# Adaptive-norm feed-forward, four batches on one core: reciprocal root with a Newton step, new order of the batches, output tiles finished on VectorE

**Trace summary.** How to read it: one execution, slowest core, us unless ns; L and a number is a source line. 1 busy time by engine, 2 the same in 40 slices (tenths; PEclk the granted TensorE clock), 3 DMA queues, 4 the chain that set the end, 5 groups by cost and what they waited for, 6 DMA issues and landing times.

```text
span 474.2 us, 5239 instructions
## 1 busy us (share of the span) xinstructions
PE 433.0 (91%) x1864; PEld 344.8 (73%) x1864; DVE 308.6 (65%) x410; ACT 247.0 (52%) x404; POOL 88.4 (19%) x136
## 2 busy tenths in 40 slices
PE   8999999999999949999996999899699989987981
PEld 7888878888888728877784777688477768855661
DVE  5768785953988762837468374747636564669666
ACT  6636535868856754468334355833526574143132
POOL 3340000300215000000263300027310003740011
PEclk9999999999999979999999899999889999988996
DMA  8655775652544200000006000000300000130002
GB/s 274 237 237 148 229 229 173 205 196 87 179 154 175 93 1 0 1 0 0 24 12 231 26 0 1 0 24 37 140 1 1 0 1 0 67 112 0 0 2 88
DMA packets 12846, 40.12 MB, mean 85 GB/s; under 512 B 2322, under 2 KB 2322, under 8 KB 11796
## 3 DMA queue, kind: packets, MB, share of 16 engines
q1 hardware_dynamic: 12820, 39.78, 24.3%
HBM read 34.53 MB, written 5.24 MB: 84 GB/s over the span
## 4 chain that ended last, share of the span: by engine, by line
PE 49%; ACT 20%; DVE 20%; issue 8%; POOL 3%; DVEq 0%; POOLq 0%
PE bank L1147 23%; PE bank L1217 10%; PE bank L1285 9%; DVE fold L1011 6%; DVE work L977 4%; ACT z_h L694 4%; DVE work L971 2%; ACT h_h L694 2%; DVE work L1033 2%; ACT L588 2%; ACT L712 2%; ACT fold L703 2%; DVE fold L1013 1%; DVE fold L1012 1%; PE bank L1134 1%
## 5 line engine op out<-in xcount | busy, mean ns | idle before, releaser
L1011 DVE RECIPROCAL fold<-fold 128x512 f32<-128x512 f32 x8 | 26.8, 3353 | 53.0 <-ACT fold L712 53.0
L1217 PE MATMUL bank<-x_h,mb_h 128*128 128x512 f32 x128 | 52.1, 407 | 6.6 <-ACT amp L588 5.0
L1285 PE MATMUL bank<-h_h,stage_h 128*128 128x512 f32 x128 | 53.1, 415 | 3.0 <-DVE h_l L999 3.0
L694 ACT ACTIVATE z_h<-work 128x512 fp32r<-128x512 f32 x32 | 20.1, 628 | 64.7 <-DVE work L971 36.3
L1217 PE MATMUL bank<-x_h,mb_l 128*128 128x512 f32 x128 | 51.5, 403 | 0.0
L1217 PE MATMUL bank<-x_l,mb_h 128*128 128x512 f32 x128 | 51.5, 402 | 0.0
L1285 PE MATMUL bank<-h_l,stage_h 128*128 128x512 f32 x128 | 51.0, 398 | 0.0
L1285 PE MATMUL bank<-h_h,stage_l 128*128 128x512 f32 x128 | 51.0, 398 | 0.0
L451 POOL TENSOR_TENSOR corr<-var,newton_a 128x2 f32<-128x2 f32 (+1 forms) x11 | 4.3, 390 | 202.6 <-DVE var L1018 202.0
L1217 PEld LDWEIGHTS bank<-x_h,mb_h 128*128 128x128 f32 x128 | 24.9, 195 | 14.4 <-ACT amp L588 6.3
L999 DVE TENSOR_TENSOR z_l<-work,z_h 128x512 fp32r<-128x512 f32 x32 | 24.9, 777 | 15.9 <-ACT z_h L694 14.6
(11 more groups left out here) (187 smaller groups left out, 1086.5 us busy)
## 6 DMA issues: line engine op xcount, KB each, us to landing
raw<-in_ent SPq DMA_DIRECT2D x24, 512.0 KB, 4.7
work<-in_ent SPq DMA_DIRECT2D x8, 512.0 KB, 4.5
raw<-in_xr SPq DMA_DIRECT2D x4, 1024.0 KB, 4.8
out<-raw SPq DMA_DIRECT2D x16, 256.0 KB, 2.5
raw<-in_path SPq DMA_DIRECT2D x6, 512.0 KB, 3.8
fold<-in_ap SPq DMA_DIRECT2D x8, 256.0 KB, 5.6
amp<-in_xt SPq DMA_DIRECT2D x2, 1024.0 KB, 5.2
path_t<-in_xt SPq DMA_DIRECT2D x2, 1024.0 KB, 5.8
```

The costliest lines, as they stand in the source:

```text
L694: nc.scalar.activation(feature_h[st + 1][:, m, :], work[:, m, :], ACT.Copy).then_inc(zhi, 1)
L1011: own.inc(nc.vector.reciprocal(tau_q, tau), dve)
L1217: nc.tensor.matmul(dst, a[:, k, c], v[:, k, :], start=k == 0 and n == 0, stop=False)
L1285: last = nc.tensor.matmul(dst, a, v, start=k == 0 and p == 0, stop=k == KT - 1 and p == 2)
```

**Old kernel.**

| what | value |
|---|---|
| median of 3 runs | 474.95 us (474.07 to 476.78) |
| the profiled execution's own time | 476.06 us |
| its span, mean granted clock | 474.2 us, 0.967 |
| TensorE matmuls, busy | 433.0 us (91%) |
| VectorE busy | 308.6 us (65%), 410 instructions |
| ScalarE busy | 247.0 us (52%), 404 instructions |
| GpSimd busy | 88.4 us (19%), 136 instructions |

**Task.**

```python
c = x @ W.T + scalings[idx] * ((x @ A[idx].T) @ Bm[idx].T)      # adapters of rank 16, one for each batch
amp = sigmoid(c @ amp_w + amp_b)
ph = tanh(c @ ph_w + ph_b) * pi
h = (cos(ph) + sin(ph)) * amp
for l in range(2):
    ent = (h @ ent_w[l] + ent_b[l]) @ ent_pw[l] + ent_pb[l]
    h = layer_norm(h + ent, ln3_g[l], ln3_b[l])
    t = [h @ path_w[l, p] + path_b[l, p] for p in range(2)]
    interf = sum(t[p] * (cos(phase[l, p]) + sin(phase[l, p])) for p in range(2))
    h = layer_norm(h + interf, ln4_g[l], ln4_b[l])
return x + h
```

**Patch.** The sum of squares' root becomes a reciprocal root on ScalarE, followed on VectorE by a Newton step of three operations instead of a reciprocal and two operations (the factor -0.5 sits in the bias column). The slices use three banks instead of two, and the low-rank product of batches 1 and 2 a bank of its own. In batch 0 the spreading of bias rows 2 and 3 moves behind the first fill. On VectorE the products x_low come before or between the features, and the output tile is finished in two VectorE operations (gain, then scale and residual), where before VectorE did scale and gain and GpSimd the addition.

```diff
-        Y_BANK, S_BANK, P_BANK, NORM_BANK = KT, 0, 1, 3
+        Y_BANK, S_BANKS, NORM_BANK = KT, 3, 3
...
+        def p_bank(b):
+
+            return bank[1 if b == 0 else 2]
...
                 if with_next:
                     token_scale(b, 2)
 
-                    for i in range(NT):
-                        pool.wait_ge(gained, b * NT + i + 1)
-                        nc.gpsimd.tensor_tensor(res[:, i, :], work[:, i, :], res[:, i, :],
-                                                ALU.add).then_inc(out_done, 1)
-
...
-                source = bank[S_BANK + s % 2] if source is None else source
+                source = bank[s % S_BANKS] if source is None else source
...
                     act.wait_ge(added, sums(b - 1, 2, 2 + n))
+                    act.wait_ge(sq_done, b * NT)
...
-                nc.scalar.activation(tau, bank[NORM_BANK][:, :], ACT.Sqrt).then_inc(tau_root, 1)
+                nc.scalar.activation(tau, bank[NORM_BANK][:, :], ACT.Abs_reciprocal_sqrt).then_inc(tau_root, 1)
...
                 if b == 0:
-                    bias_rows(2)
                     act.wait_ge(llo, KT)
...
                     feature_tile(b, 0, m)
-                    if b == 0 and m in (1, 2):
-                        stage_tile(2, m + 1)
-                if b == 0:
-                    bias_rows(3)
+                    if b == 0 and m == 1:
+                        stage_tile(2, 2)
+                    if b == 0 and m == 2:
+                        p_high(b + 1, p_bank(b))
+                        stage_tile(2, 3)
                 if with_next:
-                    p_high(b + 1, bank[P_BANK])
-                    if b == 0:
-                        last_rows()
+                    if b:
+                        p_high(b + 1, p_bank(b))
                     for s in FILL[0]:
                         next_gate(b, s)
+                        if b == 0:
+                            bias_rows(2 + s)
                 norm_root(b, 0)
...
                     for s in FILL[1]:
                         next_gate(b, s)
+                        if b == 0 and s == 2:
+                            last_rows()
...
-                                        0.5 / math.sqrt(D) if st else 1.0, None, ALU.mult).then_inc(col_set, 1)
+                                        -0.5 / math.sqrt(D) if st else 1.0, None, ALU.mult).then_inc(col_set, 1)
...
                 dve.wait_ge(tau_root, b * 2 + st + 1)
-                own.inc(nc.vector.reciprocal(tau_q, tau), dve)
-                own.inc(nc.vector.tensor_tensor(tau_q, bank[NORM_BANK][:, :], tau_q, ALU.mult), dve)
-                nc.vector.tensor_tensor(tau, tau, tau_q, ALU.add).then_inc(tau_done, 1)
+                own.inc(nc.vector.tensor_tensor(tau_q, bank[NORM_BANK][:, :], tau, ALU.mult), dve)
+                own.inc(nc.vector.tensor_tensor(tau, tau_q, tau, ALU.mult), dve)
+                nc.vector.scalar_tensor_tensor(tau, tau, -3.0, tau_q, ALU.add, ALU.mult).then_inc(tau_done, 1)
...
             def gain_out(b, i):
 
+                dve.wait_ge(sq_done, b * NT + i + 1)
+                nc.vector.tensor_tensor(work[:, i, :], work[:, i, :], gb[:, 0, :], ALU.mult).then_inc(gained, 1)
+
+            def finish_out(b, i):
+
                 n = 3 * NT + i
                 dve.wait_ge(r_done, b * 2 + i // 2 + 1)
-                nc.vector.scalar_tensor_tensor(work[:, i, :], work[:, i, :], rstd[:, n:n + 1], gb[:, 0, :],
-                                               ALU.mult, ALU.mult).then_inc(gained, 1)
+                dve.wait_ge(res_done, b * NT + i + 1)
+                dve.wait_ge(gained, b * NT + i + 1)
+                nc.vector.scalar_tensor_tensor(res[:, i, :], work[:, i, :], rstd[:, n:n + 1], res[:, i, :],
+                                               ALU.mult, ALU.add).then_inc(out_done, 1)
...
             def batch(b, with_next):
+                if b:
+                    gain_out(b - 1, 3)
+                if with_next and b:
+                    for k in range(KT):
+                        x_low(b + 1, k)
+                for m in range(KT):
+                    feature_out(b, 0, m)
+                    if b == 0 and m == 0:
+                        for k in range(KT):
+                            x_low(b + 1, k)
+                    if m > 1:
+                        square_add(b, 0, m - 1)
+                    z_low(b, 0, m)
+                    if b and m == 1:
+                        finish_out(b - 1, 2)
+                        finish_out(b - 1, 3)
+                    if b == 0 and m == 1:
+                        stage_tile(2, 2)
+                    if b == 0 and m == 2:
+                        p_low(b + 1, p_bank(b))
+                        stage_tile(2, 3)
+                square_add(b, 0, KT - 1)
+                if with_next and b:
+                    p_low(b + 1, p_bank(b))
                 if b == 0:
                     bias_centre(2)
-                if with_next:
-                    for k in range(KT):
-                        x_low(b + 1, k)
-                if b:
-                    gain_out(b - 1, 2)
-                    gain_out(b - 1, 3)
-                for m in range(KT):
-                    feature_tile(b, 0, m)
-                    if b == 0 and m in (1, 2):
-                        stage_tile(2, m + 1)
-                square_add(b, 0, KT - 1)
-                if b == 0:
                     bias_centre(3)
-                if with_next:
-                    p_low(b + 1, bank[P_BANK])
-                if b == 0:
-                    bias_columns(3)
-                    dve.wait_ge(col_set, 3)
                 norm_tau(b, 0)
                 for m in range(KT):
                     feature_tile(b, 1, m)
                 square_add(b, 1, KT - 1)
+                if b == 0:
+                    bias_columns(3)
+                    dve.wait_ge(col_set, 3)
                 norm_tau(b, 1)
...
                         token_out(b, i)
-                    gain_out(b, 0)
-                    gain_out(b, 1)
+                        gain_out(b, i - 1)
+                    finish_out(b, 0)
+                    finish_out(b, 1)
...
                 elif n == 2:
-                    pe.wait_ge(stage_done, STAGES * KT)
+                    pe.wait_ge(tau_done, 1)
...
                     else:
-                        pe.wait_ge(col_set, 3)
+                        pe.wait_ge(stage_done, STAGES * KT)
                 else:
                     pe.wait_ge(tau_done, b * 2 + st)
+                    pe.wait_ge(col_set, 3)
...
-                pe.wait_ge(s_act, (b + 1) * NSLICE + s - 1)
-                if b == 0 and s < 2:
+                if s >= S_BANKS:
+                    pe.wait_ge(s_act, (b + 1) * NSLICE + s - 2)
+                elif s < 2:
+                    pe.wait_ge(s_act, (b + 1) * NSLICE + s - 1)
+                if b == 0 and s < S_BANKS:
                     pe.wait_ge(stage_done, 3 * KT + 1 + s)
-                slice_product(b + 1, s, bank[S_BANK + s % 2][:, :])
+                if s == 1:
+                    pe.wait_ge(p_lo, b + 2)
+                slice_product(b + 1, s, bank[s % S_BANKS][:, :])
...
                             if b == 0:
-                                spread_bias(2)
                                 pe.wait_ge(stage_done, 3 * KT + 2)
-                            p_product(b + 1, bank[P_BANK])
+                            p_product(b + 1, p_bank(b))
                         for s in FILL[st]:
+                            if b == 0 and s in (2, 4):
+                                spread_bias(2 + s // 4)
                             next_slice(b, s)
-                            if b == 0 and s == 0:
-                                spread_bias(3)
                         norm_product(b, st)
```

**Outcome.** Change in run time: -7.1%.

The changed kernel took 441.54 us (median of 4 runs, 441.23 to 443.92), the kernel before 475.87 us (4 runs, 474.07 to 477.55) beside it. The ratio is 0.929, with a 95% interval from 0.924 to 0.934: 34.3 us faster. The forecast was 449 us, from 441 to 459.

A forecast was written before the change was run, and what follows sets the result against it. TensorE was taken to bound the four batches, with a serial ScalarE-VectorE-TensorE chain in the last. 9 + 4.5 + 5.8 + 2.5 + 5.2 = 27 us, taken as 26 for new waits, gave 449 us, 8 in 10 between 441 and 459.

The forecast's parts named there:

- the root counts in batch 3 alone: Last batch: shorter operations save 2.6 us in each of two serial root chains, 5.2 us together; slices hide earlier ones.
- the wait in batch 0: Batch 0: nearly all of TensorE's 7.6 us wait at bias row 2 goes, plus about 1.5 us: about 9 us.
- the finishing of the output: VectorE's new order readies the low half 2.9 us earlier, 5.8 us over two batches; last batch comes about 2.5 us forward.
- the third bank: Slices in three batches: it removes nearly whole TensorE's 5.0 us wait for the sigmoid that frees a bank: 4.5 us.
- The way to a slower kernel: Reordered streams and more VectorE operations delay every batch's first features by 3 us or more: about 480 us, slower 0.03.

**Why the prediction was right, and where its steps were wrong.**

The forecast was 449 us (441 to 459), a gain of 26 us; measured was 441.54 us against 475.87, a gain of 34.3 us. Direction and range held, the range only just: the forecast gain was 8 us short. One step was wrong, that the root counts in batch 3 alone, and the sum had three more terms of the wrong size: the wait in batch 0 measured less than forecast, the finishing of the output more, and the third bank nothing. The 4.5 us booked for the bank stood in for part of what the root did; that the range held owes something to luck.

**The main cause.** TensorE bounds this kernel. What the change removed is waits of TensorE, in which it stood for work of ScalarE and VectorE that came late in their program order, and the slower matmuls behind those waits. TensorE's waits from 153 us on fell from 29.7 us in all (7.6 at the bias row, 7.6 for the low half of the low-rank product, 5.0 and 1.6 for sigmoid and tanh, 7.9 in batch 3) to 6.3 us. Its busy time for the same 1864 matmuls fell from 433.0 to 421.5 us, and its mean granted clock rose from 0.967 to 0.995 of full speed (0.991 in the other runs of the changed kernel). The 23.4 and 11.5 us make up the 34.8 us of span. Of the parts, the root and its bank are the largest: with the new root alone on the kernel before it took 461.6 us (16.1 us gained), with the old root and two slice banks in the changed kernel 460.46 us (17.5 us lost). With the old finishing of the output back in the changed kernel it took 454.33 us (11.5 us lost), with the wait of batch 0 put back 448.87 us (6.4 us lost).

**The wait at the bias row in batch 0, forecast 9 us: right mechanism, too large.** The forecast was that TensorE's 7.6 us of waiting for the last split stage tile would nearly all go, and 1.5 us of slow matmuls with it. With that wait put back alone in the changed kernel, TensorE stood 6.17 us and the span grew by 6.9 us. The first norm product (the matmuls that add up the squares behind the first stage) did come 9.95 us earlier with the whole change, but about 2 us of that are work moved and not saved: the matmuls that spread two bias rows run behind that norm product now, about 1 us each.

**The finishing of the output tiles, forecast 5.8 and 2.5 us: right, the first term too small.** The forecast was that VectorE's gain, freed of the wait for GpSimd's scale, would bring the low half forward by 2.9 us in two batches and the last batch by 2.5. The waits fell from 3.8 to 0.9 us, so 2.9 us it was; with the old finishing back the two batches lost 4.47 and 4.41 us, 8.9 for the 5.8, and the way to batch 3 another 2.44. What was left out is the clock: in the kernel before, the stretch from the wait's end to the norm product took 4.87 us in batch 1 and 5.80 in batch 2, in the changed kernel 3.31 us (246.74 to 250.05). The forecast counted that for the wait of batch 0 and not for these.

**The root, forecast 5.2 us in batch 3 alone, with the sentence that slices hide this chain in the earlier batches: this step failed.** The new root alone on the kernel before gained 10.6 us ahead of batch 3's roots and 4.6 us in them; with the whole change the two stretches of batch 3 gained 4.8. TensorE itself doesn't wait for the root in batches 0 to 2, and the forecast stopped there; but ScalarE runs in program order: the root, then feature tiles that need the root's result, then the tanh and sigmoid that free the slice banks. TensorE's waits for those, up to 1.7 us a time, were the root's delay, one engine further on. The timeline of the kernel before, batch 0 (root, reciprocal, the sigmoid behind the feature tiles, the slice that waited for it):

```profile
208.21 0.60 ACT L712 ACTIVATE fold<-bank 128x512 f32<-128x512 f32 x1
208.84 3.35 DVE L1011 RECIPROCAL fold<-fold 128x512 f32<-128x512 f32 x1 [7.23 <-ACT fold L712]
...
225.04 1.27 ACT L588 ACTIVATE amp<-bank,col 128x512 f32<-128x512 f32 x2
225.78 0.50 PE L1217 MATMUL bank<-x_h,mb_h 128*128 128x512 f32 x1 [1.68 <-ACT amp L588]
```

With the new root alone these waits were gone (6.6 us in three batches), and TensorE's busy time up to batch 3's roots was 4.0 us less.

**The third slice bank, forecast 4.5 us: wrong in what it credits.** The waits for the sigmoid that it was to remove did vanish, but with two slice banks the changed kernel took 442.66 us, the same within its interval (0.9301 of the time before against 0.929). With the old root and two banks it took 460.46 us, with the old root and three 453.27. Bank and root remove the same waits; beside the short root the bank has none left to remove.

**The way to a slower kernel, about 480 us:** the forecast feared sixteen more operations on VectorE that delay every batch's first features, and the saved waits coming back elsewhere. VectorE gets 12 more instructions (422 for 410), but its busy time fell from 308.6 to 288.0 us, and after 160 us TensorE has no wait above 1.1 us, in batch 0 or later. It did not come.

**What stays open.** In batch 3 the two stretches between the three norm products take 18.42 and 17.35 us with the old root in the new order, and 17.17 and 15.78 us in the kernel before, which has the same root: 2.8 us. The last twelve matmuls ahead of the norm product account for 2.2 us of it (5.00 and 4.61 us for 4.42 and 3.03), at a granted clock of 0.81 and 0.90 in the stretches for 0.90 and 1.00; the rest is the root's last operation, 1.37 us for 0.70, while GpSimd adds tiles. What lowers the clock there wasn't tried apart. Nor was the early splitting of the next batch's x on VectorE, nor the low-rank product's own bank; and of the new finishing it isn't shown how much the dropped wait for GpSimd's scale, the additions taken off GpSimd and the new place of the operations each bring.

VectorE's reciprocal of 128 x 512 took 3.35 us and a product of the same shape 0.69 us. The Trainium skill, "VectorE: DVE Perf Modes", in the section on the fixed hardware budget, says that the reciprocal is an iterative division with a repeat count of 8; the traces agree that it costs more than one pass, and show 4.8 times the product's time (3353 against 692 ns).

**What to carry to other kernels.**

A short wait of the engine that sets the time can be a third engine's delay, handed on by program order: follow it back through the engine that it names before calling a long operation hidden. Where two changes can remove the same wait, take each away, and both, before crediting one. Count with every wait of TensorE of some microseconds the slower matmuls behind it: here waits of 3.8 us came with 1.6 and 2.5 us of them.

**What the runs showed of the hardware.**

Two operations on VectorE with two operands in SBUF, scale and gain of 128 x 512, took 3.45 us in the kernel before while GpSimd added tiles of the same size, and the same two operations took 1.41 us a few microseconds earlier, when GpSimd had only its small scale operations. The 3.45 us came back when GpSimd's additions were put back into the changed kernel. The Trainium skill, "SBUF — State Buffer", in the section on SBUF's two separate sides, says that VectorE with two SBUF inputs and a GpSimd operation that reads SBUF share a port pair, which the one that starts first holds for its whole instruction while the other blocks. The traces agree, and show that the cost moves with the schedule: in the changed kernel it is batch 3's first root that runs beside GpSimd's additions. There the operation with one operand in PSUM took its usual 0.70 us, and the two with both operands in SBUF took 0.92 and 1.68 us instead of 0.69.

The reciprocal root on ScalarE took 0.60 us for 128 x 512, as the root did. The load of its function table takes 1.28 us, as that of the root's did, and at this place there were seven loads before and after. But the last token norms of batch 3 still use the ordinary root, and they now need one load more (25 in all for 24, the new one at 429.43 us). It cost no time that shows: from batch 3's third norm product to the end it took 17.93 us, and 17.90 before.
